# The last image's gates from its centered state, half 5's routing up to a unit later, and threshold compares that read PSUM

## The chip, the cores and the metric

The kernel runs on one NeuronCore of a Trainium2 chip. It uses TensorE (PE, matmuls into PSUM), VectorE (DVE), ScalarE (ACT), GpSimd (POOL) and SyncE (SP, which issues the DMAs). The engines run side by side, each through its own instructions in order, and wait for each other on semaphores. The metric is the time of one execution on the device, in microseconds; of several runs the median is taken.

## The reference

The input is four images of 128 channels and 16 x 16 pixels, so 1024 tokens of 128 channels. Four layers follow, each with a convolutional mixer and a token mixer, each behind a normalization over channels and added to the state x. What the edited lines compute:

```
# layer 0, token mixer
xf = (t - mean(t)) / sqrt(var(t) + 1e-5)          # per token
gates = xf @ gate_w                                # 1024 x 8
t = log(clip(gates, 1e-10))
8 times: t -= logsumexp(t, over tokens); t -= logsumexp(t, over experts)
...                                                # top tokens of each expert, 8 expert matmuls, combine
# layer 3, convolutional mixer ("saliency")
fm = relu(sal * w);  fm = where(fm > 0.01, fm, 0.0);  out = 1 - wf * sigmoid(scale * fm)
# layer 3, token mixer
logits = xf @ wg + bg;  top 2 of 8 experts, softmax over the two
out = sum over experts of weight * (relu(xf @ w1 + b1) @ w2 + b2)
```

The mixers of the other layers (a softmax map, a depthwise filter made from the image, a deformable pooling, two more mixtures of experts with Silu and Gelu) are not touched.

## The kernel before

Channels lie on the 128 partitions and tokens on the free axis; a half is two images (512 tokens), a tile 128 tokens. Everything stays on the chip; PSUM has eight banks of 512 columns. Precise matmuls are made of three (`mm3`): high weights by high data, low by high, high by low.

**Layer 0's token mixer.** The convolution that precedes it is computed for the first half and then image by image, so that the normalization of image 2 (`early_...`) and of image 3 overlaps with it. For image 3 PE subtracts the mean with a matmul into bank 7 (`late_center`), ACT squares it (L988), PE takes the mean of the squares over channels by a matmul that leaves it on every partition (`late_variance`, L577), ACT makes the inverse root as a logarithm and an exponential (L990, L992), DVE multiplies (L1326), and PE takes the gates of tiles 6 and 7 (`gate_tiles`, L581). Only then are all gates in bank 4; DVE clips them into `plan` (L1331), and eight Sinkhorn iterations run: PE sums the columns with a matmul of ones (L627) followed by two expert products (`expert_rows`, L620 to L622), DVE does six small operations (L1336 to L1341). ACT empties the expert products from a ring of four banks (L1039). `keep_clock(n, b)` is n matmuls on zeros into bank b (L458), which fill PE's idle time.

**The mixtures of experts.** Three of them, each on two halves: six blocks (kb 0 to 5) of eight units, one expert of one half per unit. A unit has four chunks of hidden columns in layers 1 and 2 and two in layer 3 (units 32 to 47). PE's order is written out: `first_half(n)` and `second_half(n)` interleave the first matmuls of unit n + 1 (`front`, into a bank of sums) with the second matmuls of unit n (`back`). For each chunk ACT makes the activation twice (`hidden`, L1076 high part, L1077 in place), DVE subtracts for the low part (`low`, L1442), and `back` waits for that. DVE scales a unit's result by the routing weights (`scale`, L1452, from `scores_all`), POOL adds it to x (`add_part`, L406). The weights of a block come from the previous block's time: router logits on PE (`logits`, L745, bank 7), top two on DVE (`route_start`, `route_pick`), an exponential on ACT (`route_exp`, L1082), four more small operations on DVE (`route_end`, L1518 to L1526), transposes on PE (`turn_route`, L756, into bank 7), a copy of the rows on DVE (`keep_rows`, L1539), and on SP a store of the rows to HBM and eight loads that spread them over the partitions (L297, L306).

Block 4 (units 32 to 39) also carries layer 3's saliency for the second half: PE into bank 7, ACT's rectification to `fm` in SBUF (L1104), DVE's `threshold` (L1581), ACT's tanh (L1108), DVE's update of x (L1586), then the normalization for block 5, whose routing is half 5's. In the loops over (j, f), j counts units of the block and f chunks. Each engine's order is the order of these calls; before, half 5's routing stood at

```
PE    j == 5: logits(5)    j == 7: turn_route(5)    # between first_half and second_half
ACT   after hidden (6, 1): route_exp(5)
DVE   after low (6, 1): route_start, route_pick; (7, 0): route_end; (8, 0): keep_rows
```

## Time and profile before

| | us |
|---|---|
| median of 3 runs (lowest, highest) | 397.93 (397.83, 399.51) |
| the profiled execution | 398.06 |
| its span, first to last instruction | 395.9 |
| PE busy | 378.3 (96%) |
| ACT busy | 290.4 (73%) |
| DVE busy | 259.8 (66%) |
| POOL busy | 154.8 (39%) |

The profile is of one execution. The busy time of an engine is the time in which one of its instructions runs; instructions of one engine overlap a little, so matmuls of 0.39 us follow each other every 0.23 us. The chain of waits goes back from the last instruction, at each step to what released it. A timeline row gives an instruction's start, its length, and in brackets how long its engine had been idle and who released it. Times are in us from the start of the span.

### The profile page before, as it was taken

To read this page: it belongs to the slowest core of one execution; us is meant where nothing else is said; L and a number is where in the kernel's file an instruction comes from. 1 tells how busy PE (TensorE), PEld (TensorE's weight loads), DVE (VectorE), ACT (ScalarE), POOL (GpSimd) and SP (SyncE) were. 2 spreads that over 40 slices of the span, in tenths; PEclk is the share of its full clock that TensorE was granted. 3 is DMA by queue.
4 is the path that set the end of the run, shared out by engine and by line. 5 is a ranking of instruction groups with operands and counts; after the bars stand their busy time and mean duration, and the time that the engine had idled before them with its cause. 6 is when DMAs were issued, how large, how long until landed. Compare 5 with 4: busy or idle time off the path is not lost.

```text
span 395.9 us, 5145 instructions
## 1 busy us (share of the span) xinstructions
PE 378.3 (96%) x1661; PEld 274.1 (69%) x1665; DVE 259.8 (66%) x570; ACT 290.4 (73%) x516; POOL 154.8 (39%) x134
## 2 busy tenths in 40 slices
PE   8999989989999999999999999999999999989895
PEld 2688856444557687877787677877777767656684
DVE  0755556964433865686774995757957497776776
ACT  4552446924204877978979889999899998887883
POOL 5413000910097447121575873121233366332235
PEclk9999999999999999999999999999999999999999
DMA  7960000000000043803110022043030012120232
GB/s 260 447 212 1 2 0 0 2 0 0 2 0 0 3 159 127 352 2 117 35 36 26 2 73 62 28 122 143 5 131 26 29 26 78 58 63 17 81 107 82
DMA packets 11019, 28.90 MB, mean 73 GB/s; under 512 B 1246, under 2 KB 2526, under 8 KB 10736
## 3 DMA queue, kind: packets, MB, share of 16 engines
q1 hardware_dynamic: 10992, 28.58, 21.4%
q8 instruction: 13, 0.21, 0.2%
q14 instruction: 14, 0.11, 0.1%
HBM read 27.95 MB, written 0.62 MB: 72 GB/s over the span
## 4 chain that ended last, share of the span: by engine, by line
PE 67%; ACT 15%; DVE 14%; issue 3%; POOLq 0%; POOL 0%; DVEq 0%
PE ps L435 17%; PE ps L436 16%; PE ps L437 16%; ACT hidh L1076 4%; ACT ps L1077 4%; PE ps L442 3%; PE ps L734 2%; PE ps L447 2%; DVE hidl L1442 2%; PE ps L673 1%; ACT rstd L963 1%; DVE bot L1359 1%; ACT rstd L965 1%; PE ps L458 1%; DVE small L1358 1%
## 5 line engine op out<-in xcount | busy, mean ns | idle before, releaser
L1442 DVE TENSOR_TENSOR hidl<-ps,hidh 128x512 fp32r<-128x512 f32 x160 | 108.4, 687 | 52.9 <-ACT ps L1077 51.5
L406 POOL TENSOR_TENSOR x<-x,parts 128x512 f32<-128x512 f32 x43 | 55.9, 1301 | 147.7 <-DVE parts L1452 96.9
L435 PE MATMUL ps<-xh,wh_all 128*128 128x512 f32 x160 | 74.2, 464 | 2.2 <-DVE hidl L1442 1.7
L1076 ACT ACTIVATE hidh<-ps,par 128x512 fp32r<-128x512 f32 x96 | 68.2, 711 | 8.5 <-PE ps L437 6.8
L435 PE MATMUL ps<-hidh,wh_all 128*128 128x512 f32 (+1 forms) x162 | 64.3, 397 | 4.1 <-DVE hidl L1442 3.8
L1077 ACT ACTIVATE ps<-ps,par 128x512 f32<-128x512 f32 x96 | 65.5, 682 | 0.0
L436 PE MATMUL ps<-xh,wl_all 128*128 128x512 f32 x160 | 63.4, 396 | 0.0
L436 PE MATMUL ps<-hidh,wl_all 128*128 128x512 f32 (+1 forms) x162 | 63.3, 391 | 0.0
L437 PE MATMUL ps<-hidl,wh_all 128*128 128x512 f32 (+1 forms) x162 | 63.1, 390 | 0.0
L437 PE MATMUL ps<-xl,wh_all 128*128 128x512 f32 x160 | 63.0, 394 | 0.0
L396 POOL TENSOR_TENSOR wl_all<-wa,wh_all 128x512 fp32r<-128x512 f32 x40 | 51.3, 1301 | 3.8 <-issue 0.5
L1076 ACT ACTIVATE hidh<-ps 128x512 fp32r<-128x512 f32 x64 | 38.4, 600 | 10.9 <-PE ps L437 10.8
L435 PEld LDWEIGHTS ps<-xh,wh_all 128*128 128x128 f32 x160 | 30.1, 188 | 18.4 <-DVE hidl L1442 7.7
L435 PEld LDWEIGHTS ps<-hidh,wh_all 128*128 128x128 f32 x162 | 30.4, 188 | 14.7 <-DVE hidl L1442 4.8
L1077 ACT ACTIVATE ps<-ps 128x512 f32<-128x512 f32 x64 | 38.4, 600 | 0.0
L436 PEld LDWEIGHTS ps<-xh,wl_all 128*128 128x128 f32 x160 | 30.1, 188 | 9.0 <-issue 4.3
L437 PEld LDWEIGHTS ps<-hidl,wh_all 128*128 128x128 f32 x162 | 30.4, 188 | 6.9
L436 PEld LDWEIGHTS ps<-hidh,wl_all 128*128 128x128 f32 x162 | 30.6, 189 | 6.5
L437 PEld LDWEIGHTS ps<-xl,wh_all 128*128 128x128 f32 x160 | 30.1, 188 | 7.1
L392 POOL CAST wh_all<-wa 128x1024 fp32r<-128x1024 f32 (+1 forms) x24 | 21.6, 900 | 31.7 <-DVE filt_two L1423 27.2
L958 ACT ACTIVATE sq<-ps 128x512 f32<-128x512 f32 x15 | 9.2, 612 | 23.5 <-PE ps L442 23.5
L1230 DVE TENSOR_TENSOR xn<-ps,rstd 128x512 f32<-128x512 f32 x13 | 9.0, 692 | 25.6 <-ACT rstd L965 25.6
(252 smaller groups left out, 584.2 us busy)
## 6 DMA issues: line engine op xcount, KB each, us to landing
scores_all<-rows_scratch SPq DMA_DIRECT2D x48, 256.0 KB, 3.4
wa<-in_moe SPq DMA_DIRECT2D x2, 4096.0 KB, 15.3
wa<-in_moe SPq DMA_DIRECT2D x1, 2048.0 KB, 9.7
dft_x<-in_dft_x SPq DMA_DIRECT2D x1, 640.0 KB
dft_o<-in_dft_o SPq DMA_DIRECT2D x1, 640.0 KB
w<-in_w_out SPq DMA_DIRECT2D x1, 576.0 KB, 6.8
cst<-in_consts SPq DMA_DIRECT2D x1, 512.5 KB, 5.9
x<-in_x SPq DMA_DIRECT2D x2, 256.0 KB, 2.9
```

What stands on the lines that cost most here:

```text
L392: pool.tensor_copy(wh_all[:, e, 0:w], wa[:, e, 0:w])
L396: last = pool.tensor_tensor(wl_all[:, e, cols], wa[:, e, cols], f32(wh_all[:, e, cols]), ALU.subtract)
L406: pool.tensor_tensor(half(x, h), half(x, h), parts[:, n % 2, :], ALU.add).then_inc(s["state_added"], 1)
L435: pe.matmul(o, wh, xhi, start=start, stop=False)
L436: pe.matmul(o, wl, xhi, start=False, stop=False)
L437: return pe.matmul(o, wh, xlo, start=False, stop=stop)
L442: pe.matmul(bank(center_bank(n, h)), k("center"), half(x, h), start=True, stop=True).then_inc(s["centered"], 1)
L958: act.activation(work(sq, n, h), bank(center_bank(n, h)), ACT.Square).then_inc(s["squared"], 1)
L1076: act.activation(hidh[:, n % 2, f, :], sums, func, bias=bias).then_inc(s["hidden_hi_act"], 1)
L1077: act.activation(sums, sums, func, bias=bias).then_inc(s["hidden"], 1)
L1230: dve.tensor_tensor(half(xn, h), centered, work(rstd, n, h), ALU.mult).then_inc(s["normed"], 1)
L1442: dve.tensor_tensor(hidl[:, n % 2, f, :], bank(sums_bank(n, f)), f32(hidh[:, n % 2, f, :]), ALU.subtract).then_inc(s["hidden_lo"], 1)
```

## The change

Three edits. First, image 3's gates are taken from the centered state, which DVE copies from bank 7 to SBUF (`late`), before it is divided by the deviation. PE takes the variance of each token with the tile of squares as the stationary operand and one column of the mean matrix, so that tokens lie on partitions (`token_variance`); ACT makes the inverse root of these two columns; DVE multiplies it into the gates while it clips them. The full mean matmul, logarithm and exponential follow behind that, and the image itself is multiplied in the first Sinkhorn iteration, its low part taken in the second; two of seven quiet matmuls go. Second, half 5's steps move: `logits` and `turn_route` on PE from before to after the unit's second half, `route_exp` on ACT a unit later, `route_end` and `keep_rows` on DVE a chunk later, which puts them behind that unit's scaling. Third, `threshold` compares the PSUM bank instead of its rectified copy; the factor is still the copy.

```diff
--- before.py
+++ after.py
@@ -93,7 +93,7 @@
     "neg_max", "exp_done", "exp_summed", "exp_recip",
     "bottom_done", "bottom_biased", "bottom_turned", "bottom_ready", "mixed", "mix_added", "mix_hi", "mix_lo",
     "out_conv_done", "x1_ready",
-    "gates_done", "expert_out", "expert_kept", "sink_in", "sink_sum", "plan_turned", "plan_ready",
+    "most_gates", "gates_done", "late_kept", "late_variance", "late_log", "late_rstd", "expert_out", "expert_kept", "sink_in", "sink_sum", "plan_turned", "plan_ready",
     "gate_ready", "gated", "gated_sum", "pool_gated", "pool_sum",
     "picked", "picked_turned", "combined", "combined_turned", "x2_ready",
     "keys_done", "key_max", "key_exp", "key_diag", "key_turned", "key_ready", "img_turned", "img_ready_act", "img_ready_dve",
@@ -151,6 +151,7 @@
             wb = sb("wb", [C, E, 1024], scope=scope)
         top, cen = wb[:, 0, 0:PIX], wb[:, 0, PIX:2 * PIX]
         picked = bot[0:E, :]
+        late = bot[:, 0:PIX]
 
         with ExitStack() as scope:
             img_t = sb("img_t", [C, TT, C], scope=scope)
@@ -192,6 +193,7 @@
         pool4, wpool, gate4 = piece(4), piece(12), piece(4)
         lg, lg2, ew, oh1, oh2, wgt, rem, tops, pair, m8 = [piece(64) for _ in range(9)] + [piece(8)]
         half_wf, rest_wf, half_b, half_scale = [piece(1) for _ in range(4)]
+        late_rstd = piece(2)
         gate, share = oh1, oh2
 
         def p(name, rows=C):
@@ -573,8 +575,8 @@
                 pe.matmul(bank(7, cols=PIX), k("center"), image(x, 3), start=True, stop=True).then_inc(s["centered"], 1)
 
             def late_variance():
-                pe.wait_ge(s["squared"], 4)
-                pe.matmul(bank(0, cols=PIX), k("mean"), image(sq, 3), start=True, stop=True).then_inc(s["variance"], 1)
+                pe.wait_ge(s["late_log"], 1)
+                pe.matmul(bank(2, cols=PIX), k("mean"), image(sq, 3), start=True, stop=True).then_inc(s["variance"], 1)
 
             def gate_tiles(tiles_of):
                 for t in tiles_of:
@@ -583,7 +585,19 @@
 
             def early_gates():
                 pe.wait_ge(s["early_normed"], 1)
-                gate_tiles((4, 5))
+                gate_tiles((4, 5)).then_inc(s["most_gates"], 1)
+
+            def token_variance():
+                pe.wait_ge(s["squared"], 4)
+                for i in range(2):
+                    last = pe.matmul(bank(2, cols=1, first=i), sq[:, (6 + i) * C:(7 + i) * C], k("mean")[:, 0:1], start=True, stop=True)
+                last.then_inc(s["late_variance"], 1)
+
+            def late_gates():
+                pe.wait_ge(s["late_kept"], 1)
+                for i in range(2):
+                    last = pe.matmul(bank(3, cols=E, first=i * E), late[:, i * C:(i + 1) * C], p("gate_w"), start=True, stop=True)
+                last.then_inc(s["gates_done"], 1)
 
             conv33(1, xph, xpl, s["mix_shift_hi"], s["mix_shift_lo"], s["mix_hi"], s["mix_lo"], 0, s["out_conv_done"], s["wo_split"], halves=(0,),
                    between={(0, 2): lambda: turn_bottom(1), (0, 3): lambda: sum_exp(1), (0, 4): lambda: mix(1)})
@@ -596,10 +610,10 @@
             late_center()
             early_gates()
             keep_clock(2, 5)
+            token_variance()
+            late_gates()
             late_variance()
-            keep_clock(5, 5)
-            pe.wait_ge(s["normed"], 4)
-            gate_tiles((6, 7)).then_inc(s["gates_done"], 1)
+            keep_clock(3, 5)
             pe.wait_ge(s["norm_hi"], 3)
             pe.wait_ge(s["norm_lo"], 3)
             pe.wait_ge(s["we_split"], 1)
@@ -933,10 +947,6 @@
                     variance(6, 1)
                 elif j == 4:
                     variance(7, 1)
-                elif j == 5:
-                    logits(5)
-                elif j == 7:
-                    turn_route(5)
                 second_half(4 * E + j)
                 if j == 0:
                     center(6, 1)
@@ -944,6 +954,10 @@
                     saliency(1)
                 elif j == 3:
                     center(7, 1)
+                elif j == 5:
+                    logits(5)
+                elif j == 7:
+                    turn_route(5)
 
             for j in range(E - 1):
                 first_half(5 * E + j)
@@ -986,8 +1000,12 @@
                     act.activation(image(xh, 2), image(xn, 2), ACT.Copy).then_inc(s["early_hi"], 1)
                     act.wait_ge(s["centered"], 4)
                     act.activation(image(sq, 3), bank(7, cols=PIX), ACT.Square).then_inc(s["squared"], 1)
+                    act.wait_ge(s["late_variance"], 1)
+                    act.activation(late_rstd, bank(2, cols=2), ACT.Ln, bias=k("eps5")).then_inc(s["late_log"], 1)
+                    act.wait_ge(s["late_log"], 1)
+                    act.activation(late_rstd, late_rstd, ACT.Exp, scale=-0.5).then_inc(s["late_rstd"], 1)
                     act.wait_ge(s["variance"], 4)
-                    act.activation(image(rstd, 3), bank(0, cols=PIX), ACT.Ln, bias=k("eps5")).then_inc(s["log_var"], 1)
+                    act.activation(image(rstd, 3), bank(2, cols=PIX), ACT.Ln, bias=k("eps5")).then_inc(s["log_var"], 1)
                     act.wait_ge(s["log_var"], 4)
                     act.activation(image(rstd, 3), image(rstd, 3), ACT.Exp, scale=-0.5).then_inc(s["rstd"], 1)
                     act.wait_ge(s["normed"], 4)
@@ -1196,7 +1214,7 @@
                         inverse_root(7, 1)
                     elif (j, f) == (5, 1):
                         high_part(7, 1)
-                    elif (j, f) == (6, 1):
+                    elif (j, f) == (7, 1):
                         route_exp(5)
             for n in range(5 * E + 1, UNITS):
                 for f in range(2):
@@ -1322,13 +1340,17 @@
             dve.wait_ge(s["early_hi"], 1)
             dve.wait_ge(s["early_normed"], 1)
             dve.tensor_tensor(image(xl, 2), image(xn, 2), f32(image(xh, 2)), ALU.subtract).then_inc(s["early_lo"], 1)
-            dve.wait_ge(s["rstd"], 4)
-            dve.tensor_tensor(image(xn, 3), bank(7, cols=PIX), image(rstd, 3), ALU.mult).then_inc(s["normed"], 1)
-
-
-
+            dve.wait_ge(s["centered"], 4)
+            dve.wait_ge(s["squared"], 4)
+            dve.tensor_copy(late, bank(7, cols=PIX)).then_inc(s["late_kept"], 1)
+            dve.wait_ge(s["most_gates"], 1)
+            dve.tensor_scalar(plan[:, 0:6 * E], bank(4, cols=6 * E), 1e-10, None, ALU.max)
             dve.wait_ge(s["gates_done"], 1)
-            dve.tensor_scalar(plan, bank(4, cols=64), 1e-10, None, ALU.max).then_inc(s["sink_in"], 1)
+            dve.wait_ge(s["late_rstd"], 1)
+            for i in range(2):
+                last = dve.tensor_scalar(plan[:, (6 + i) * E:(7 + i) * E], bank(3, cols=E, first=i * E), late_rstd[:, i:i + 1], 1e-10,
+                                         ALU.mult, ALU.max)
+            last.then_inc(s["sink_in"], 1)
             plan3 = tiles(plan)
             for it in range(8):
                 dve.wait_ge(s["sink_sum"], it + 1)
@@ -1340,6 +1362,9 @@
                 step(dve.reciprocal(r8b, r8))
                 dve.tensor_tensor(plan3, plan3, over(r8b, E), ALU.mult).then_inc(s["sink_in"], 1)
                 if it == 0:
+                    dve.wait_ge(s["rstd"], 4)
+                    dve.tensor_tensor(image(xn, 3), late, image(rstd, 3), ALU.mult).then_inc(s["normed"], 1)
+                elif it == 1:
                     dve.wait_ge(s["norm_hi"], 4)
                     dve.wait_ge(s["normed"], 4)
                     dve.tensor_tensor(image(xl, 3), image(xn, 3), f32(image(xh, 3)), ALU.subtract).then_inc(s["norm_lo"], 1)
@@ -1578,7 +1603,7 @@
             def threshold(h):
 
                 dve.wait_ge(s["sal_rectified"], h + 1)
-                dve.scalar_tensor_tensor(fm, fm, TH, fm, ALU.is_gt, ALU.mult).then_inc(s["sal_ready"], 1)
+                dve.scalar_tensor_tensor(fm, bank(7), TH, fm, ALU.is_gt, ALU.mult).then_inc(s["sal_ready"], 1)
 
             def saliency_half(h):
                 dve.wait_ge(s["sal_sig"], h + 1)
@@ -1739,9 +1764,9 @@
                     elif (j, f) == (6, 1):
                         route_start(5)
                         route_pick(5)
-                    elif (j, f) == (7, 0):
+                    elif (j, f) == (7, 1):
                         route_end(5)
-                    elif (j, f) == (8, 0):
+                    elif (j, f) == (8, 1):
                         keep_rows(5)
             low(5 * E + 1, 0)
             low(5 * E + 1, 1)
```

## Rows read from the trace of the kernel before

**Rows 1.** The page: TensorE's granted clock in 40 slices of the span, in tenths.

```profile
PEclk9999999999999999999999999999999999999999
```

**Rows 2.** Timeline, 47 to 55 us: start, length, engine, line, operation, idle before.

```profile
47.19 0.95 PE L581 MATMUL ps<-par,xn 128*128 128x8 f32 x8
...
49.30 0.59 PE L577 MATMUL ps<-sq,cst 128*128 128x256 f32 x2
...
49.73 1.24 PE L458 MATMUL ps<-quiet 128*128 128x512 bf16 x5
49.93 0.47 ACT L990 ACTIVATE rstd<-ps,cst 128x256 f32<-128x256 f32 x1 [0.84 <-PE ps L577]
...
50.89 0.43 DVE L1326 TENSOR_TENSOR xn<-ps,rstd 128x256 f32<-128x256 f32 x1 [1.78 <-ACT rstd L992]
...
51.37 0.61 PE L581 MATMUL ps<-par,xn 128*128 128x8 f32 x4 [0.39 <-DVE xn L1326]
...
52.39 0.41 PE L627 MATMUL ps<-small,cst 128*128 128x64 f32 x2 [0.41 <-DVE small L1331]
...
54.37 0.44 PE L627 MATMUL ps<-small,cst 128*128 128x64 f32 x2
```

**Rows 3.** Timeline, 349 to 353 us, all engines.

```profile
349.47 1.38 POOL L406 TENSOR_TENSOR x<-x,parts 128x512 f32<-128x512 f32 x1 [0.69 <-DVE parts L1452]
...
349.63 1.77 DVE L1581 SCALAR_TENSOR_TENSOR sq<-sq 128x512 f32<-128x512 f32 x1
...
351.43 0.72 ACT L1108 ACTIVATE sq<-sq,small 128x512 f32<-128x512 f32 x1 [1.42 <-DVE sq L1581]
...
352.06 0.50 PE L435 MATMUL ps<-hidh,wh_all 128*128 128x512 f32 x1 [1.61 <-DVE hidl L1442]
```

**Rows 4.** The line of the threshold: count, shortest, median and longest in ns.

```profile
L1581 DVE SCALAR_TENSOR_TENSOR sq<-sq x2: 693/1230/1768, 300.1 to 349.6; 128x512 f32<-128x512 f32 x2
```

**Rows 5.** Timeline, 322 to 325 us, VectorE and GpSimd.

```profile
322.60 0.75 DVE L1452 SCALAR_TENSOR_TENSOR parts<-ps,par,scores_all 128x512 f32<-128x512 f32 x1
...
323.50 1.29 POOL L406 TENSOR_TENSOR x<-x,parts 128x512 f32<-128x512 f32 x1 [2.38 <-DVE parts L1452]
...
323.87 0.98 DVE L1518 SCALAR_TENSOR_TENSOR small<-small 128x32 f32<-128x32 f32 x1
```

**Rows 6.** Timeline, 359 to 371 us.

```profile
359.61 1.06 PE L745 MATMUL ps<-par,xn 128*128 128x8 f32 x8 [0.46 <-DVE xn L1230]
...
360.06 0.69 DVE L1442 TENSOR_TENSOR hidl<-ps,hidh 128x512 fp32r<-128x512 f32 x1 [0.51 <-ACT ps L1077]
...
365.05 0.23 ACT L1082 ACTIVATE small<-small 128x32 f32<-128x32 f32 x1 [2.26 <-DVE small L1487]
...
366.54 0.69 DVE L1442 TENSOR_TENSOR hidl<-ps,hidh 128x512 fp32r<-128x512 f32 x1 [0.77 <-ACT ps L1077]
...
367.37 0.47 PE L435 MATMUL ps<-hidh,wh_all 128*128 128x512 f32 x1 [1.37 <-DVE hidl L1442]
...
367.91 0.75 DVE L1452 SCALAR_TENSOR_TENSOR parts<-ps,par,scores_all 128x512 f32<-128x512 f32 x1
...
368.57 1.28 DVE L1442 TENSOR_TENSOR hidl<-ps,hidh 128x512 fp32r<-128x512 f32 x2
...
369.11 1.29 POOL L406 TENSOR_TENSOR x<-x,parts 128x512 f32<-128x512 f32 x1 [4.29 <-DVE parts L1452]
...
370.13 0.40 PE L435 MATMUL ps<-xh,wh_all 128*128 128x512 f32 x1
```

**Rows 7.** The chain that ended last: start, length of the piece, what.

```profile
370.29 0.23 PE ps L435
```

**Rows 8.** Timeline, 371 to 378 us, SP's issues and VectorE.

```profile
371.95 6.28 SPq L306 DMA_DIRECT2D scores_all<-rows_scratch  x5
...
377.14 0.74 DVE L1452 SCALAR_TENSOR_TENSOR parts<-ps,par,scores_all 128x512 f32<-128x512 f32 x1
```

**Rows 9.** The first load of the last block's weights, issued at 371.95: time to landing.

```profile
DMA to landing us min/median/max: 3.3/3.3/3.3
```

## The prediction, made before the result was known

> **What bounds the kernel now.** I read the chain of waits first, because TensorE (PE) is busy nearly throughout and a busy share says nothing of single stages; then the timeline of the three stretches in which the edited lines run, engine by engine; then the DMA issues behind the moved routing. Three things are to be seen. Around 50 us the chain is serial: mean matmul, logarithm, exponential, multiply, gate matmuls, clip, and only then Sinkhorn's first sum of columns at 52.39; PE has nothing of its own to do there but quiet matmuls [rows 2]. At 349.63 VectorE's (DVE's) second threshold compare lasts 1.77 us, and PE stands still for 1.61 us behind it, ScalarE (ACT) for 1.42 us [rows 3]. Between 359 and 368 us PE waits twice more: 0.46 us before the router logits of half 5, and 1.37 us before it takes the second products of unit 39, because ACT stood 2.26 us at that half's routing exponential [rows 6]. From 370.13 on PE streams one product every 0.23 us [rows 6, 7] and nothing but PE matters until the last scalings. So the edit is worth what it takes out of these three places, as far as nothing else comes late in its stead.
>
> **Part 1, the last image's gates.** The start is the square's end; PE's first matmul after it streams at 49.30 [rows 2]. That matmul now is the variance per token: two tiles of one column, four instructions. The nearest row has eight columns: eight such instructions take 0.95 us, 0.12 each [rows 2], so 0.48, streaming until 49.78. Meanwhile DVE copies the centered image out of PSUM; the nearest row is the multiply on the same 128x256, 0.43 us [rows 2], so it is done by 49.73 and the late gates (the same four instructions as before, 0.48) follow until 50.26. ACT takes its small logarithm when the token variance has drained: a group of four takes 0.61 us from its first start [rows 2], so at 49.94. A small ACT pass took 0.23 us [rows 6], so logarithm and exponential end at about 50.2 and 50.45. DVE then needs two small scalings. Four small operations of the routing stood between the end of the 366.54 operation and 367.91, under 0.2 each [rows 6]; so Sinkhorn's input is ready at about 50.9.
>
> But PE isn't. Behind the late gates its queue now holds the full mean matmul (which also waits for the small logarithm, 50.2, no later than the gates), 0.43 us from 49.30 to 49.73, and three quiet matmuls; five took 1.24, so three are 0.74 [rows 2]. 50.3 + 0.43 + 0.74 gives 51.47 for the first sum of columns, against 52.39: **0.9 us**. The quiet matmuls, not the gates, are what ends last; they also hide the whole small chain with half a microsecond to spare. Bounds: if both narrow groups cost their drained 0.61 and ACT's small passes as much as the wide one (0.47), 0.6; if PE's queue cost nothing, 1.4.
>
> What moved to later costs nothing, for these covers. The image's multiply (0.43) now stands in the first Sinkhorn iteration at the place where the subtraction stood, beside PE's sum of columns, 0.41 and its latency [rows 2]; without that cover it would cost 0.43 once. Its rstd is ready by about 52, when that iteration is half done. The subtraction goes to the second iteration under the same cover. ACT's in-order queue now waits for that multiply (to about 53.9) before it makes the high part and begins to empty the expert products: two passes later, at about 55, the first bank is free. PE asks for one in the third iteration only; iterations are 1.98 us apart [rows 2], so at 55.4 or later. From there on the work up to the first expert block is one chain, so the 0.9 arrives.
>
> **Part 2, the threshold compares.** The slow compare began 0.16 us after GpSimd (POOL) had begun an add on x at 349.47 and ended just after it [rows 3]; the same line's other execution took 0.69 [rows 4]. Of the same kind is 323.87: a 128x32 operation with both inputs in SBUF lasted 0.98, until 0.06 after POOL's add of 323.50 had ended [rows 5]. An operation with one input in PSUM is not held: of the two at 368.57, together 1.28, the second ran wholly beside the add of 369.11 [rows 6]. Reading PSUM, the compare is of the form of the scaling at 367.91: 0.75 [rows 6], so it ends at 350.38 instead of 351.40: **1.0 us**. ACT's tanh, started at 351.43, waited for it alone, and the subtraction for which PE waited until 352.06 stood behind it in DVE's queue [rows 3]; both come 1.0 earlier. PE keeps 0.6 of its 1.61 idle, so the whole 1.0 is taken. The state's update behind the tanh keeps clear of POOL's add, which ends at 350.75 or so. The other half's compare goes from 0.69 to 0.75 with no POOL beside it; I take these 0.06 as hidden, and they are too little to change the sum. Bounds: 0.8 (another operation held for a moment) to 1.05.
>
> **Part 3, the routing of half 5.** I replay the queues in the times of the kernel before; part 2 shifts all of this evenly. PE, without logits in the middle of unit 37, goes on at 359.15 with three products (0.7), then needs the subtraction at 360.06, which ends at 360.75 [rows 6]: so it waits a microsecond where it waited 0.46. Three products more, then the logits, 1.06 [rows 6]: 362.55, later than before. Now the gain: ACT is not held by the exponential any more, so unit 39's first half comes out early; DVE takes it when its routing start is done. DVE was free 0.77 before 366.54 [rows 6], so at 365.77, and PE, after fifteen products at 366.05, gets it at 366.5 instead of 367.37. Nine more products bring it to the transposes of the routing at 368.6.
>
> Here a new wait arises. The end of the routing used to stand ahead of unit 38's scaling; now it stands behind it. Neighbours on DVE overlap by 0.09 (the two at 368.57 take 1.28, rows 6), so the scaling would run from 366.37 to 367.12 and the second subtraction of unit 39 from 367.03. POOL starts its add 0.15 after a scaling's end, as at 323.50 [rows 5], so from 367.27 to 368.56 (1.29, rows 6). The routing's first operation there has both inputs in SBUF and is due at 367.63: it is the one that was held at 323.87. It would end at 368.62, the three others by 369.2, and PE's transposes wait 0.65 us for them. With half the logits' 1.06 for four transposes, the next unit's product starts at 369.75 against 370.13; less 0.1 for one more restart of PE, **0.3 us**. The page "SBUF — State Buffer" of the Trainium skill, section "Who interferes with whom", says the same against this edit: a VectorE instruction with two SBUF inputs and a GpSimd instruction that reads SBUF exclude each other, and the one that starts first holds the port to its end. By that rule alone DVE would keep the full gain if it came first; here it is 0.36 us behind by the rows.
>
> The rows of the last block leave for HBM later too: the copy moves from before the scaling of unit 39 to behind unit 40's second subtraction, some 1.2 us later by the same replay. SP's store and then eight loads stand behind it. The first load went out at 371.95 [rows 8] and landed 3.3 us later [rows 9], at 375.25; it was used at 377.14 [rows 8]. Now: landing 376.45, use at 376.8. It fits by 0.4; nothing else stands behind these loads on SP but the output, which goes out at the end.
>
> Bounds of part 3: POOL's own add of unit 38 started 0.45 after its scaling (367.91 + 0.75 to 369.11, rows 6), not 0.15; so much later it would hold the routing until 368.9 and leave 0. With no hold: 0.3 + 0.65 = 0.95.
>
> **Sum.** 0.9 + 1.0 + 0.3 = 2.2 us off the profiled execution's 398.06 (span 395.9 and 2.2 around it): **395.8**. That execution lies 0.1 above the median of the runs, so the two need no correction between them.
>
> **Rivals.** (a) DVE gets ahead of POOL in part 3, or POOL's add does not reach into the routing: 0.65 more, 395.2. For it: the two starts are 0.36 us apart, and a start that shifts by that much turns it. Against: 0.15 is how adds follow scalings. (b) Part 1 gives half of what I say, because the narrow matmuls with one column and the copy follow each other less tightly, or part 2's gain is partly held elsewhere: about 1.2 in all, 396.9. (c) The edit's waits only change place: part 3 costs (PE at the subtraction of unit 37 and at the transposes, the last block's loads 1 us late) up to 1.0, and part 1 nothing: 398. (d) Slower: PE's clock. Two of seven quiet matmuls are gone and single-column matmuls stand in their place. The clock was full in every slice [rows 1], also with the gaps above. If it fell to the lower of its two levels (1.2 GHz) after 50 us, PE's work there would take twice as long; from 2.2 us of work on the chain done at that level the edit loses, and twice that gives 400.3. Nothing in the rows speaks for it, since PE has fewer gaps after the edit. (e) The threshold is held in spite of PSUM, so that the change doesn't do what it says: 1.0 less, 396.8; against it the second operation of 368.57.
>
> **How the numbers follow.** Within 0.5% (about what a measurement of this kernel can tell from no change) is within 2.0 us; the forecast lies just beyond. My forecast gets 0.52, with its own spread of 0.4 either way; about 0.10 of it falls below 2.0. (a) 0.15; (b) 0.15; (c) 0.08; (d) 0.04; (e) 0.06. Faster by over 0.5%: 0.42 + 0.15 = 0.57. Slower: 0.04 from (d) and a little of (c), 0.05. Between: 0.38. The range runs from all three parts at their upper ends but the last bound of part 1 (1.0 + 1.05 + 0.95, 395.0, and 0.2 for the runs' spread) to part 1 or part 2 nearly lost (397.2).
>
> **What would show it.** Right: the first sum of columns near 51.5, directly behind a quiet matmul; the second compare at about 0.75 with POOL beside it, and PE idle 0.6 there; ACT no longer idle before the routing exponential; the routing's first operation of half 5 lasting near 1 us, ending with POOL's add, and PE waiting for it at the transposes; the scaling of unit 40 without a wait. Wrong: a first sum that starts on DVE's release rather than behind the quiet matmuls; a compare still over 1 us; a wait of DVE for scores after 375; a granted clock below full.

## The result and the profile after

The kernel after takes 396.37 us, median of 22 executions (394.96 to 400.68); the kernel before, executed between them, 398.73, median of 22. Median against median that is 2.36 us, 0.59%. The ratio of the compared executions is 0.9963, interval 0.9946 to 0.998: it leaves out the kernel before's five executions near 404 as disturbed and keeps the kernel after's five near 400, which is why it stands for a step of 1.50 us between the means, where without these ten the step is 2.40. The profiled execution of the kernel after took 400.26, and it is one of those five:

```profile
core 0: 398.5 us, clock 0.986
```

Its page, the granted clock of TensorE in 40 slices (the line that answers to [rows 1]):

```profile
PEclk9999999998699999999999999999999999999999
```

And the windows of that stretch (start and end, their sum, PE's busy time and instructions, granted clock, DMA share, GB/s):

```profile
94.00:96.00 2.00, 1.77 (x8) 1.00 0.00 0
96.00:98.00 2.00, 2.00 (x13) 0.79 0.00 0
98.00:100.00 2.00, 2.00 (x7) 0.50 0.04 8
...
106.00:108.00 2.00, 2.00 (x5) 0.65 0.00 0
```

From 97.2 to 107.4 us the clock stood at 1.2 GHz, half of full, with PE busy all the time. The timeline shows what ran: the filter of layer 1, in which sixteen matmuls of 49 columns (L700) took 2.00 us at full clock and the next sixteen (L707) 3.49, against 1.88 for the same line in an execution whose clock stayed up (the row shown with e4_lead_fill below).

```profile
95.33 2.00 PE L700 MATMUL ps<-key_d,keye 49*128 49x49 f32 x16
97.26 2.07 PE L687 MATMUL ps<-img_t,dft_x 128*128 128x512 f32 x2
99.12 3.49 PE L707 MATMUL ps<-key_t,img_t 128*128 128x49 f32 x16
```

So this trace can be compared with [rows 2 to 8] only stretch by stretch. Up to 97 us the kernel after was 1.37 us ahead (the line of the first series began at 95.33, in the kernel before at 96.70); at 111 it was behind by 3.4. The three edited places, read on their own:

**The gates** (answers to [rows 2]; start, length, engine, line, operation, idle before).

```profile
49.05 0.50 PE L593 MATMUL ps<-cst,sq 128*128 128x1 f32 x4
...
49.42 0.61 PE L599 MATMUL ps<-par,bot 128*128 128x8 f32 x4
49.59 0.26 ACT L1004 ACTIVATE small<-ps,cst 128x2 f32<-128x2 f32 x1 [0.75 <-PE ps L593]
49.88 0.20 ACT L1006 ACTIVATE small<-small 128x2 f32<-128x2 f32 x1
...
49.90 0.70 PE L579 MATMUL ps<-sq,cst 128*128 128x256 f32 x2
50.19 0.36 DVE L1351 TENSOR_SCALAR small<-ps,small 128x8 f32<-128x8 f32 x2 [0.71 <-ACT small L1006]
...
50.44 0.81 PE L460 MATMUL ps<-quiet 128*128 128x512 bf16 x3
...
51.09 0.33 PE L641 MATMUL ps<-small,cst 128*128 128x64 f32 x2
...
51.45 0.23 DVE L1358 TENSOR_REDUCE small<-ps 128x8 f32<-128x64 f32 x1 [0.90 <-PE ps L641]
```

The first sum of columns starts at 51.09 behind the third quiet matmul, not behind DVE, whose input was ready at 50.55. From the first gate matmuls at 46.93 to DVE's first use of that sum at 51.45 pass 4.52 us; in the kernel before 5.64 (47.19, [rows 2], to 52.83). **1.12 us.**

**The threshold** (answers to [rows 3]).

```profile
352.88 1.39 POOL L408 TENSOR_TENSOR x<-x,parts 128x512 f32<-128x512 f32 x1 [0.69 <-DVE parts L1477]
...
353.04 0.68 DVE L1606 SCALAR_TENSOR_TENSOR sq<-ps,sq 128x512 f32<-128x512 f32 x1
...
353.76 0.72 ACT L1126 ACTIVATE sq<-sq,small 128x512 f32<-128x512 f32 x1 [0.34 <-DVE sq L1606]
...
354.38 0.50 PE L437 MATMUL ps<-hidh,wh_all 128*128 128x512 f32 x1 [0.53 <-DVE hidl L1467]
```

The compare lasts 0.68 with POOL's add beside it from 0.16 before its start to 0.55 after its end; it took 1.77. ACT's idle time falls from 1.42 to 0.34, PE's from 1.61 to 0.53. From POOL's add to PE's next product pass 1.50 against 2.59: **1.09 us.**

**The routing** (answers to [rows 6 to 8]).

```profile
363.13 0.50 PE L437 MATMUL ps<-hidh,wh_all 128*128 128x512 f32 x1 [0.93 <-DVE hidl L1467]
...
368.73 0.74 DVE L1477 SCALAR_TENSOR_TENSOR parts<-ps,par,scores_all 128x512 f32<-128x512 f32 x1
...
368.96 0.47 PE L437 MATMUL ps<-hidh,wh_all 128*128 128x512 f32 x1 [0.48 <-DVE hidl L1467]
...
369.91 1.28 POOL L408 TENSOR_TENSOR x<-x,parts 128x512 f32<-128x512 f32 x1 [2.76 <-DVE parts L1477]
...
369.99 1.25 DVE L1543 SCALAR_TENSOR_TENSOR small<-small 128x32 f32<-128x32 f32 x1
...
371.96 0.60 PE L770 MATMUL ps<-cst,small 128*8 128x128 f32 x4 [0.66 <-DVE small L1551]
...
372.32 0.48 PE L437 MATMUL ps<-xh,wh_all 128*128 128x512 f32 x1
...
373.68 0.67 DVE L1564 COPY rows<-ps 8x512 f32<-8x512 f32 x1
...
375.86 4.63 SPq L308 DMA_DIRECT2D scores_all<-rows_scratch  x5
...
379.40 0.74 DVE L1477 SCALAR_TENSOR_TENSOR parts<-ps,par,scores_all 128x512 f32<-128x512 f32 x1
```

PE waits 0.93 before unit 37's second products, 0.48 (1.37 before) at unit 39's, and then 0.66 at the transposes, because the routing's first operation took 1.25 us, to 371.24, where POOL's add ended at 371.19. From the 354.38 product to the first product of unit 41 at 372.32 pass 17.94 us, in the kernel before 18.07 (352.06 to 370.13): **0.13 us.** The last block's first load leaves at 375.86 and the scaling that needs it starts at 379.40 without a wait.

### The profile page after: what moved, and what is told of

The parts are those of the page before. It is cut to its first block, busy times and chain, and to the rows that moved or that the text cites. A ratio compares the mean times of both kernels' runs of the same rounds, so it can differ in the third digit from the quotient of the medians.

```text
span 398.5 us, 5156 instructions
## 1 busy us (share of the span) xinstructions
PE 382.1 (96%) x1663; PEld 277.6 (70%) x1667; DVE 261.7 (66%) x573; ACT 290.4 (73%) x518; POOL 154.5 (39%) x134
## 4 chain that ended last, share of the span: by engine, by line
PE 68%; ACT 15%; DVE 14%; issue 3%; POOLq 0%; POOL 0%; DVEq 0%; ACTq 0%
PE ps L437 16%; PE ps L438 15%; PE ps L439 15%; ACT hidh L1094 4%; ACT ps L1095 4%; PE ps L444 3%; PE ps L687 2%; PE ps L748 2%; PE ps L449 2%; DVE hidl L1467 2%; PE ps L460 1%; ACT rstd L977 1%; DVE bot L1384 1%; ACT rstd L979 1%; DVE small L1383 1%
```

## The experiments

All kernels were executed in turns with the kernel before. Because the clock falls in some executions and not in others, the table below sorts them by the mean granted clock that is recorded with each time: at least 0.9985, from 0.9925 to 0.998, and below. (For the 22 executions of the kernel before in the section above no clock is recorded; they are not in the table.) Profiles show what lies behind these means. All five profiled executions at a mean of 0.996 have a fall of 3 to 4 us in block 4, the short fall; both of those below 0.9925 have one of 7 to 10 us between 97 and 107 us, the long fall. The one at 0.998 (e2_no_quiet) has neither: its clock is full to 391.9 us and falls there, behind PE's last product. So the middle column is a mixture. Of the kernel before's 90, the 23 at 0.997 and 0.998 have a median of 398.11, no longer than at full clock, and the 67 at 0.993 to 0.996 one of 399.06. No execution of the kernel before with a mean below 0.9925 was profiled; that its fall lies at the same place rests on e3_before_fill.

| count: median us | 0.9985 and more | 0.9925 to 0.998 | below 0.9925 |
|---|---|---|---|
| before, all sets | 34: 398.22 | 90: 398.89 | 48: 404.33 |
| after, two sets | 10: 395.85 | 16: 396.47 | 8: 400.19 |
| e1_gates | 5: 397.23 | 0 | 7: 402.50 |
| e1_threshold | 6: 396.69 | 0 | 6: 401.90 |
| e1_routing | 4: 398.06 | 4: 399.40 | 4: 404.21 |
| e2_route_ahead | 4: 394.74 | 5: 396.26 | 3: 399.64 |
| e2_no_quiet | 1: 395.15 | 7: 396.15 | 3: 399.16 |
| e2_fill | 6: 396.74 | 1: 398.04 | 0 |
| e3_logits | 2: 395.32 | 3: 395.74 | 7: 398.85 |
| e3_all | 3: 395.37 | 1: 395.93 | 8: 400.18 |
| e3_two_fill | 4: 396.28 | 1: 396.46 | 7: 401.10 |
| e3_before_fill | 5: 399.17 | 7: 400.54 | 0 |
| e4_lead_fill | 3: 395.28 | 5: 396.63 | 0 |
| e4_wait_fill | 6: 396.41 | 3: 396.82 | 0 |
| e4_best | 6: 395.93 | 3: 396.55 | 0 |
| e5_before_lead | 7: 398.47 | 4: 399.03 | 1: 404.22 |
| e5_version | 5: 394.71 | 4: 395.66 | 3: 399.30 |
| e6_shift | 8: 394.87 | 3: 395.45 | 1: 399.75 |

Between the first two rows the step is 2.37 us in the first column, 2.42 in the second (2.45 between the 67 and 9 executions with a mean of 0.993 to 0.996), 4.14 in the third.

**Each part alone.** e1_before is the kernel before once more; the others are it with one of the three edits.

```diff
e1_gates:      the diff's first edit only
e1_threshold:  -dve.scalar_tensor_tensor(fm, fm, TH, fm, ...)   +dve.scalar_tensor_tensor(fm, bank(7), TH, fm, ...)
e1_routing:    the moved steps of half 5 only
```

> The kernel before, unchanged, for the granted clock of its runs. Theory A (TensorE's clock falls near 100 us in some executions of either kernel, and the change has no part in it): some of these runs, about a fifth, show a mean clock below 0.99 too and lie 4 us or more above the rest. Theory B (the change made the clock fall, through the two quiet matmuls that it drops or the single-column matmuls that it adds): the mean clock stays at 0.996 or more in all of them.

> The kernel before with the first edit alone (last image's gates). Both theories: where the clock is full, 1.1 us less than the kernel before, since the first Sinkhorn sum reached VectorE 1.4 us earlier in the trace of after, 0.25 of it from an earlier start. Theory A: mean clocks spread as in the kernel before. Theory B: it has runs with a mean clock of 0.986, which the edits of threshold and routing alone don't have.

> The kernel before with the third edit alone: the compare reads PSUM. The step as predicted: second compare 0.7 us instead of 1.8, TensorE's idle before the second products of unit 35 falls from 1.6 to 0.5, total 1.0 less where the clock is full (ratio 0.9974). A rival: the order of events behind it eats the gain, 0 to 0.3 less.

> The kernel before with the second edit alone: half 5's routing steps later. The step as predicted: a gain of 0.1 to 0.3 us only, with the routing's first operation held for over 1 us by GpSimd's add and TensorE waiting 0.6 us or more at the transposes. A rival: without the faster compare the order differs, the operation is not held, and it gains 0.9.

Ratios: 0.9969 [0.9936, 1.0003], 1.0 [0.9947, 1.0054], 0.9984 [0.9943, 1.0025], 1.0013 [0.9988, 1.0037]: none says anything, since each set holds long falls. At full clock the parts are 1.0, 1.5 and 0.2 us below the kernel before; the traces give 1.12 (first sum 4.52 after the gate matmuls), 1.09 (1.50 from POOL's add to PE's product, where the kernel before has 2.59) and 0.1. The threshold's six times lie from 396.31 to 397.99, so its 1.5 is not read as more than the 1.09. In e1_routing POOL's add held the routing's first operation as expected: it lasted 1.25, and PE waited 0.68 at the transposes. The kernel before had the long fall in 10 of the 49 executions of this set, so the change is not needed for it (theory B is out); the three partial kernels had it in 17 of 36, and why more often no run shows. The profiled execution of e1_before shows the second place at which the clock falls, behind the wait that [rows 3] show:

```profile
350.00:352.00 2.00, 0.38 (x2) 1.00 0.39 130
352.00:354.00 2.00, 2.00 (x6) 0.73 0.00 0
354.00:356.00 2.00, 2.00 (x5) 0.50 0.18 50
```

From 352.9 to 356.3 us the clock is at 0.50, right behind two microseconds in which PE was busy for 0.38.

**The kernel after, with single steps changed.** e2_after repeats it; e2_route_ahead puts the routing's end ahead of unit 38's scaling; e2_no_quiet drops the three quiet matmuls ahead of the first sum; e2_fill adds six quiet matmuls at 88 to 101 us.

```diff
e2_route_ahead  -  scale(n - 1)  ...  elif (j, f) == (7, 1): route_end(5)
                +  elif (j, f) == (7, 1): route_end(5); scale(n - 1)
e2_no_quiet     -  late_variance(); keep_clock(3, 5)
                +  late_variance()
e2_fill         -  keep_clock(5, 7)        # ahead of the key matmuls
                +  keep_clock(6, 7)
                -  keep_clock(3, 3)        # ahead of the first image piece
                +  keep_clock(4, 3)
                +  keep_clock(1, 3)        # behind image pieces 0 and 1, and in the middle of both narrow series
```

> The changed kernel, unchanged, on the chip of the next three, for its runs at full clock and its mean clocks. Both theories of the clock: where it is full, 395.8; a fifth to a half of the runs with a lower mean clock, as in the kernel before.

> The changed kernel with one line moved: the end of half 5's routing stands ahead of unit 38's scaling and behind unit 39's second subtraction, so that GpSimd's add can't run beside it. If the hold is what ate the routing's gain: its first operation back to 0.2 us, TensorE's wait of 0.66 at the transposes gone, the next unit's product 0.8 earlier, so 395.0 at full clock. Rival (TensorE is fed late there for other reasons, the scaling's delay among them): 0.2 or less.

> The changed kernel without the three quiet matmuls behind the last image's mean matmul. If TensorE's own queue ends last before the first Sinkhorn sum: that sum 0.45 to 0.6 earlier and the kernel 0.4 to 0.5 faster at full clock, VectorE's scaled gates then being what it waits for. If VectorE's input ended last already: no change. If quiet matmuls there are what keeps the clock: more runs with a lower mean clock, and a fall right behind 50 us.

> The changed kernel with six more quiet matmuls between 88 and 100 us (two in waits, four between the narrow matmuls of the filter stage). If the clock falls there because TensorE does too little ahead of it: no run below a mean clock of 0.99, at 0.4 to 0.9 us more where the clock was full anyway (four times 0.21), 396.4. If the fall comes from elsewhere: as many runs with a low mean clock as in the changed kernel, 4 us above the others.

e2_after: 0.9963 [0.9931, 0.9994], as before. e2_route_ahead: 0.9942 [0.9912, 0.9973], 1.1 below the kernel after at full clock, and PE no longer waits at the transposes: the routing's first operation ran 0.18 instead of 1.25, so POOL's add was all that held it:

```profile
366.64 0.18 DVE L1543 SCALAR_TENSOR_TENSOR small<-small 128x32 f32<-128x32 f32 x1
...
367.94 0.60 PE L770 MATMUL ps<-cst,small 128*8 128x128 f32 x4
```

e2_no_quiet: 0.9956 [0.9929, 0.9984], with the long fall in 3 of 11. DVE has the first sum 4.20 after the gate matmuls instead of 4.52, so 0.32 earlier, less than the 0.45 to 0.6 that I gave it. In the kernel after the quiet matmuls did end last; without them PE's weight load for the sum waits 0.47, and the sum starts 0.14 behind the end of DVE's scaled gates. e2_fill: 0.9958 [0.9937, 0.9978]; no execution with the long fall among seven, at 0.9 us.

In e2_after and e2_route_ahead the clock fell at 361 us, two microseconds behind PE's new wait of 0.93 and the narrow logits:

```profile
358.00:360.00 2.00, 1.07 (x7) 1.00 0.00 0
360.00:362.00 2.00, 2.00 (x12) 0.77 0.00 0
362.00:364.00 2.00, 2.00 (x6) 0.50 0.00 0
364.00:366.00 2.00, 2.00 (x9) 0.87 0.00 0
```

**The new wait filled, and which quiet matmuls matter.** e3_logits is e2_route_ahead with the logits between `front(38, 1)` and `back(37, 1)`; e3_all adds e2_no_quiet's edit and the two quiet matmuls inside the narrow series; e3_two_fill has these two alone; e3_before_fill is the kernel before with e2_fill's six.

```diff
e3_logits  -  second_half(37); logits(5)
           +  front(38, (1,)); logits(5); back(37, (1,))
```

> The kernel after the change with two orders altered: the routing's last operations of half 5 stand ahead of unit 38's scaling (the run before showed 1.1 us for that), and the router logits of half 5 on TensorE stand between the first products of unit 38's second chunk and the second products of unit 37's, where PE waited 0.93 us for the subtraction. The whole work is done. Theory that the wait and the logits are both PE time on the path: the logits' 0.7 streamed fill the 0.93, so at full clock 394.1 (394.74 measured without this step), at least 0.3 less if the subtraction of unit 38 becomes the bound: 394.4. Theory that the clock falls at 361 us because PE stood still there and then ran single-row-block logits: no fall at 361 to 366 us in the profile, and executions between the full-clock value and 398 become rare. Rival, that these falls have nothing to do with that place: as many of them as before, 396.0. The fall at 97 to 107 us is untouched: about one execution in four near 399.

> The same with two steps more: the three quiet matmuls ahead of Sinkhorn's first sum of columns are gone (0.3 to 0.7 less in the run that did it alone), and one quiet matmul stands in the middle of each series of 16 narrow 49-column matmuls of layer 1 (0.22 each). Whole work. At full clock 394.1 - 0.4 + 0.45 = 394.1. If the fall at 97 to 107 us comes from these narrow series, the executions near 399 are gone; if it comes from the short waits ahead of them or by chance, about one in four stays near 399.

> The kernel after the change with one quiet matmul in the middle of each of the two narrow series of layer 1, and nothing else. At full clock 395.83 + 0.45 = 396.3. If the narrow series alone bring the clock down, no execution above 399 among the runs; if the two waits of 0.2 us for keys and the third ahead of the image pieces are needed for it, which the six quiet matmuls of the earlier run also filled, about one in four near 400.6.

> The kernel before the change with the six quiet matmuls of the earlier run at 88 to 101 us. Theory that the slow executions of the kernel before (404, in 17 of 78 executions) come from the same place as the fall traced in the kernel after (97 to 107 us): none near 404 among the runs, and the time is 398.24 + 0.9 = 399.1 at full clock, 399.8 with a fall in block 4. Rival, that they come from elsewhere: about one in five near 405.

Ratios 0.9964 [0.9936, 0.9993], 0.9991 [0.9954, 1.0029], 1.0003 [0.9962, 1.0045], 1.0013 [0.9995, 1.0031]. The logits filled the wait of 0.93, but a wait of 0.64 came at unit 39's second products instead, and at full clock the kernel is 0.6 slower than e2_route_ahead: that expectation fell. Its profile shows no fall at 361 us, and one of its twelve executions has a mean of 0.996, but seven have the long fall, so this says little of the short one. The expectation on the narrow series fell too: with two quiet matmuls inside them, 15 of 24 executions had the long fall. With all six in the kernel before, none of twelve had it, and none was near 404.

**Four of them, two of them.** e4_wait_fill has the six without the two inside the series, e4_lead_fill the first two alone; e4_best is e2_fill with e2_route_ahead's edit; e5_before_lead is the kernel before with the first two; e5_version is e4_lead_fill with e2_route_ahead's edit.

```diff
e4_lead_fill  -  keep_clock(5, 7)
              +  keep_clock(6, 7)
              -  keep_clock(3, 3)
              +  keep_clock(4, 3)
```

> The kernel after the change with one quiet matmul more ahead of the key matmuls and one more ahead of the first image piece in layer 1, where TensorE waited 0.23 and 0.26 us; they lie in these waits. Whole work. At full clock 395.8. If the waits ahead of the narrow series bring the clock down, no execution above 399; if the narrow series or the total matters, one in four to one in two near 400.3.

> The kernel after the change with those two and two more, one behind each of the first two image pieces, ahead of the two narrow series; none inside the series. At full clock 395.8 + 0.45 = 396.3. If the series need work ahead of them, no execution above 399; if all six are needed, one in four to one in two near 400.7.

> The kernel after the change with all six quiet matmuls and with the routing's last operations of half 5 ahead of unit 38's scaling. Whole work. 394.74 + 0.9 = 395.6 at full clock, at most 396.9 with a fall in block 4, none above 398; median 2.5 to 3 below the kernel before.

> The kernel before the change with one quiet matmul more in each of the two waits ahead of the narrow series of layer 1. Whole work. If these waits bring the clock down at 97 to 107 us in this kernel too, no execution near 404, 398.2 at full clock and 399.0 with a fall in block 4, median 398.9. Against the kernel after with the same two (395.28 and 396.63) that leaves 2.4 to 2.9 for the change. If the fall of the kernel before is another one, one in four near 404.

> The kernel after the change with the same two quiet matmuls, and with the routing's last operations of half 5 ahead of unit 38's scaling. Whole work. 395.28 - 1.0 = 394.3 at full clock, near 395.9 with a fall in block 4, none above 398; ratio to the kernel before 0.990.

e4_lead_fill's row of PE in the filter stage, the clock full throughout:

```profile
88.06 1.46 PE L460 MATMUL ps<-quiet 128*128 128x512 bf16 x6
89.53 1.06 PE L676 MATMUL ps<-xn,par 128*49 128x512 f32 x2
...
92.69 1.02 PE L460 MATMUL ps<-quiet 128*128 128x512 bf16 x4
93.75 1.10 PE L687 MATMUL ps<-img_t,dft_x 128*128 128x512 f32 x2
94.91 1.98 PE L700 MATMUL ps<-key_d,keye 49*128 49x49 f32 x16
...
97.78 1.88 PE L707 MATMUL ps<-key_t,img_t 128*128 128x49 f32 x16
```

Both added matmuls lie in what were waits of 0.23 and 0.26 and cost nothing. Ratios: e4_lead_fill 0.9923 [0.9894, 0.9951], e4_wait_fill 0.9934 [0.9909, 0.996], e4_best 0.9928 [0.9902, 0.9954], e5_before_lead 1.001 [1.0, 1.002], e5_version 0.9945 [0.991, 0.998].

Counted over all sets, the long fall came in 86 of 277 executions with none of these matmuls, in 15 of 24 with the two inside, in 5 of 44 with the first two, and in 0 of 37 with at least the four. If the first two did nothing, 14 of 44 would have been expected, and the kernel before had 21 of 59 in the same three sets; so they help, but e5_version's three of twelve show that they are not enough. What else decides, and why the kernel before had it in 1 of the 12 executions of e1_before and in 8 of the 17 of e6_shift's set, stays open. e5_before_lead against e4_lead_fill is the change alone with the same two, on two chips: 3.2 us at full clock, from seven executions and three, and 2.4 with a fall in block 4. Their two traces, both at full clock, give 2.1: from the first gate matmuls to the last store's issue pass 346.81 and 344.98 us, and around the span 2.09 and 1.81.

**Late starts by place in the queue.** Comparing when instructions start with when their releasers end, one of POOL's adds and one of DVE's subtractions stand out in every trace. POOL's adds begin 0.15 after a scaling, the add of unit 38 alone 0.44 (369.91 above; 0.45 in [rows 6]). DVE's subtractions follow ACT by 0.10; in all kernels with the gate edit that of unit 47's first chunk follows by 0.45, in all without it, it doesn't, and another does, in the kernel before the one at 335.95. The gate edit lengthens DVE's queue and not POOL's, and POOL's late add stays that of unit 38. The last unit in the kernel after:

```profile
390.58 0.65 ACT L1095 ACTIVATE ps<-ps,par 128x512 f32<-128x512 f32 x1
...
391.69 0.69 DVE L1467 TENSOR_TENSOR hidl<-ps,hidh 128x512 fp32r<-128x512 f32 x1 [0.45 <-ACT ps L1095]
...
392.52 0.36 PE L437 MATMUL ps<-hidh,wh_all 128*128 128x256 f32 x1 [0.55 <-DVE hidl L1467]
```

PE waits 0.55 there, 0.20 in the kernel before. e6_shift is e4_lead_fill with both queues shifted.

```diff
e6_shift  +  for i in range(12): dve.memset(spare[:, i:i + 1], 0.0)       # head of DVE's queue
          +  for i in range(12, 20): pool.memset(spare[:, i:i + 1], 0.0)  # POOL, layer 0
```

> The kernel of the run with two quiet matmuls more (e4_lead_fill), with twelve single-column writes to an unused column put at the head of VectorE's queue and eight in GpSimd's queue in layer 0, where both engines stand idle. Whole work. If the place in the queue decides: GpSimd's add of unit 38 starts 0.15 after its scaling instead of 0.44, the routing's first operation lasts near 0.95 instead of 1.26 and TensorE waits 0.35 instead of 0.68 at the transposes; VectorE's subtraction of unit 47 follows ScalarE by 0.10, and TensorE waits 0.20 instead of 0.53 before that unit's first products; together 0.65 less, 394.6 at full clock, unless the late starts come down on other instructions that somebody waits for. If contention at the places makes them late: both late as before, 395.3.

```profile
363.44 0.74 DVE L1482 SCALAR_TENSOR_TENSOR parts<-ps,par,scores_all 128x512 f32<-128x512 f32 x1
...
364.33 1.29 POOL L411 TENSOR_TENSOR x<-x,parts 128x512 f32<-128x512 f32 x1 [2.46 <-DVE parts L1482]
...
364.70 0.97 DVE L1548 SCALAR_TENSOR_TENSOR small<-small 128x32 f32<-128x32 f32 x1
...
366.39 0.60 PE L773 MATMUL ps<-cst,small 128*8 128x128 f32 x4 [0.39 <-DVE small L1556]
```

```profile
380.79 0.65 ACT L1098 ACTIVATE ps<-ps,par 128x512 f32<-128x512 f32 x1
...
381.90 0.69 DVE L1472 TENSOR_TENSOR hidl<-ps,hidh 128x512 fp32r<-128x512 f32 x1 [0.99 <-ACT ps L1098]
...
386.60 0.36 PE L440 MATMUL ps<-hidh,wh_all 128*128 128x256 f32 x1 [0.18 <-DVE hidl L1472]
```

All came as the place in the queue says: POOL's add 0.15 behind the scaling, the routing's first operation 0.97 (1.25), PE's wait at the transposes 0.39 (0.66) and at the last unit 0.18 (0.55). The late starts moved to other instructions, POOL's to the add at 347.89 (0.46 behind its scaling) and DVE's to the subtraction at 381.90 (0.46 behind ACT), and PE waits for neither. From the first gate matmuls to the last store's issue pass 344.33 us, in e4_lead_fill 344.98. That this is the 0.65 expected is in part luck: PE's wait in the filter, which the expectation did not hold, fell by 0.24 as well (shown below), and the three waits together by 0.88; some 0.2 went elsewhere. Ratio 0.9936 [0.9906, 0.9966], median 395.38.

Six of these kernels have ratios from 0.9923 to 0.9945 where the kernel after has 0.9963: e2_route_ahead, e4_lead_fill, e4_wait_fill, e4_best, e5_version and e6_shift. Their intervals overlap with each other and with the kernel after's, so no one of them is shown to be faster; what the counts show is that the long fall is rarer with the first two quiet matmuls and came in no execution with at least the four.

## Why the prediction was right or wrong

**The edits.** The forecast of 2.2 us holds where the clock is the same: 2.37 at full clock, 2.45 where the mean is 0.993 to 0.996. Walked through with e4_lead_fill, whose clock is full as in [rows 1]:

| | forecast | e4_lead_fill against before |
|---|---|---|
| part 1, first sum of columns | 0.9 | 1.12 |
| filter of layer 1, DVE | none | -0.24 |
| part 2, threshold | 1.0 | 1.08 |
| part 3, routing | 0.3 | 0.11 |
| last unit, DVE | none | -0.33 |
| time around the span | none | 0.35 |
| sum | 2.2 | 2.09 |

(Taken as a whole, from the first gate matmuls to the last store's issue, the step is 1.67, 346.65 against 344.98, and with the 0.35 around the span 2.02. The two traces' spans differ by more, 2.3, but 0.66 of that lies ahead of the gate matmuls, whose start was anywhere from 46.35 to 47.74 in the 20 traces of either sort.)

**Part 1** was bounded by the right thing, PE's queue; it was undersized by 0.2: from the first narrow matmul to the first sum pass 2.04 us (49.05 to 51.09) where I had 2.17, since four matmuls with one column cost 0.37 and not the 0.48 of those with eight, and that sum reached DVE 0.08 sooner than in the kernel before (0.36 for 0.44). The covers held: the multiply at 52.85 and the subtraction at 54.87 stood beside PE's sums. **Part 2** came as told, down to PE's 0.53.

**Part 3** is the term that was mis-sized. The mechanism was right in each step, ACT free for unit 39, the routing's end behind the scaling, its first operation held to POOL's end, PE's 0.66 at the transposes, the loads in time. But I started POOL's add 0.15 after the scaling, by the usual row, and kept the 0.45 of this very add, which [rows 6] show, as an outer bound. It was the row to take: e6_shift shows that the 0.3 between them belongs to that instruction's place in POOL's queue, which the edit doesn't alter. That PE's wait came out at the 0.65 of the forecast is luck: in the times of before (2.32 earlier than in this trace), PE was free for the transposes at 368.98 where I had 368.6, and the routing ended at 369.58 where I had 369.2. The four transposes then took 0.36 and not 0.53, so 0.13 is left of the 0.3. The rule of the Trainium skill, "SBUF — State Buffer", section "Who interferes with whom", that the forecast weighed agrees with this trace: the add came 0.08 ahead and held the operation for its whole length, and without that meeting (e2_route_ahead) it took 0.18.

**Two losses and a gain that no part had.** The gate edit adds entries to DVE's queue ahead of everything that follows, and late starts came down on two places for which PE waits: the last unit's subtraction (0.33) and, by a pause of 0.15 within the filter's four multiplications, `filt_two` (PE waits 0.78 there instead of 0.54, in e6_shift 0.54 again; the two lines, first of e4_lead_fill, then of e6_shift):

```profile
106.83 1.13 PE L721 MATMUL ps<-par,filt_two 128*113 128x128 f32 x8 [0.78 <-DVE filt_two L1448]
```

```profile
106.44 1.13 PE L724 MATMUL ps<-par,filt_two 128*113 128x128 f32 x8 [0.54 <-DVE filt_two L1453]
```

Outside the span the gate edit gained 0.35: 1.73 to 1.85 us around it in all fourteen profiled executions that have it, 2.09 to 2.16 in all six that don't. Why, no run shows; so that the sum came out near 2.2 is in part luck, since this gain made up for 0.35 of the 0.57 that the two late starts took.

**The time.** I forecast 395.8; at full clock it is 395.85, but the median is 396.37, and the ratio says 0.37% where I gave the most chance to over 0.5%. The step that failed is the base: "the clock was full in every slice [rows 1]", and that this execution and the median of the runs "need no correction between them", taken from one profile and three times. Of 172 executions of the kernel before, 57 are near that sort (a mean clock of 0.997 or more, median 398.20); 67 have a mean of 0.993 to 0.996 and take 0.8 more, and 48 have a lower one and take 6.1 more. The median to sum against was 398.73, not 397.93, and 2.4 off it is 396.3, inside my range. That the step by the ratio is 1.5 and not 2.4 is the long fall of five executions of the kernel after, as the section on the result works out. Of the signs that I set, those for being right all came, and of those for being wrong one, a granted clock below full.

**Rival (d)** had the mechanism and the wrong subject. I asked whether the change makes the clock fall, saw nothing for it, and gave it 0.04. The clock falls in executions of both kernels, by the mean clock in 67 of 172 of the kernel before for a short and in 48 for a long stretch, and the long one costs the kernel after 4.3 us where it costs the kernel before 6.1. It is not the edit's doing (48 of 172 before, 8 of 34 after), but it decides what the comparison says. Rivals (b), (c) and (e) are out by the rows of the three parts; (a) is e2_route_ahead's order: in the three pairs of kernels that differ in it alone (after and e2_route_ahead, e2_fill and e4_best, e4_lead_fill and e5_version) it gained 1.11, 0.81 and 0.57 at full clock, where I had 0.65.

## To carry to other kernels

Before a sum of fractions of a microsecond is made from one profile, look at the granted clock of every execution: where it differs, forecast the executions with each kind of fall by themselves. Where narrow matmuls follow short waits of TensorE, fill the waits ahead of them with matmuls on zeros: where they lie in the wait they cost nothing, and with the two inside waits and at least two more the fall came in none of 37 executions. A start that is late in the trace of before on one instruction is that instruction's price; take it in the sum, and when an edit lengthens a queue, look for where the late start has gone.

## What the runs showed of the hardware

The clock can fall to 1.2 GHz while PE's busy share is full: ahead of the long fall of the kernel after PE ran narrow matmuls, with waits of 0.17 to 0.26 between the groups before them, ahead of the short one it had stood still for 0.93 (e2_after) or 1.62 us (e1_before). The same kernel on the same chip has the fall in one execution and not in the next. The Trainium skill, "TensorE: Matmul & The Clock Gate", Part 1, says that the chip's look at TensorE's activity runs freely and is not tied to the kernel's start; a fall that comes in some executions of one program agrees with that, and no run here shows the phase itself.

Late starts of 0.29 to 0.35 us sit at fixed places of an engine's queue and move when entries are put in ahead of them. The Trainium skill, "Runtime: NRT & Kernel Launch", section "Instruction fetch mechanics", says that each engine's instructions are loaded in blocks while it runs, at a cost that is mostly hidden. The late starts may be the boundaries of such blocks; no run here shows where a block begins, so their cause stays open.
